# Level products of a gated-linear-attention layer as one 48-column matmul per chunk and head, with VectorE's list, the pace of the small products and the set loads rearranged

**Profiler page.** The page is one execution under the profiler, slowest core; times in us unless marked ns, Lnnn a source line. Parts: engine busy times, 40 slices in busy tenths (PEclk is TensorE's granted clock), DMA queues, the critical chain, the costliest instruction groups (busy, mean ns, idle before and its releaser), DMA issues.

```text
span 722.4 us, 31412 instructions
## 1 busy us (share of the span) xinstructions
PE 635.0 (88%) x14728; PEld 346.4 (48%) x14728; DVE 461.5 (64%) x736; ACT 230.9 (32%) x320; POOL 189.4 (26%) x150
## 2 busy tenths in 40 slices
PE   0899979998889789979798999889899969899987
PEld 0445434444444445545454555455455545455543
DVE  5878878589995955395659870648993373853031
ACT  3654444435331332313311233321123321123341
POOL 1126233242111111114601121531121253121252
PEclk9999998999998879989999999999999989999999
DMA  9553454500132610004501000721000010100012
GB/s 274 186 201 108 145 213 147 175 30 30 60 119 88 253 43 5 4 4 157 197 4 63 4 5 4 273 82 63 4 4 5 4 61 3 63 5 4 5 39 78
DMA packets 33329, 57.95 MB, mean 80 GB/s; under 512 B 4784, under 2 KB 13104, under 8 KB 32176
## 3 DMA queue, kind: packets, MB, share of 16 engines
q1 hardware_dynamic: 29792, 55.65, 22.0%
q10 hardware_dynamic: 3408, 0.31, 0.4%
HBM read 37.07 MB, written 18.87 MB: 77 GB/s over the span
## 4 chain that ended last, share of the span: by engine, by line
PE 63%; DVE 23%; issue 8%; POOL 3%; ACT 2%; DMA 1%; DVEq 0%; SPq 0%; POOLq 0%; ACTq 0%
PE gla L972 16%; PE acc L940 15%; PE two L926 14%; PE gla L914 5%; PE acc L952 4%; PE two L914 4%; DVE qblk L788 2%; DVE qm L811 2%; DVE qm L803 2%; PE acc L972 2%; DVE st L630 1%; DVE Qd L696 1%; DVE Kd L697 1%; POOL hid L447 1%; PE gla L901 1%
## 5 line engine op out<-in xcount | busy, mean ns | idle before, releaser
L474 POOL TENSOR_TENSOR hh<-hid,hh 128x512 f16<-128x512 f32 x64 | 76.9, 1202 | 343.0 <-ACT hh L601 343.0
L940 PE MATMUL acc<-wdn,hh 128*128 128x512 bf16 x512 | 130.2, 399 | 0.5 <-issue 0.4
L926 PE MATMUL two<-X,wup 128*128 128x512 f16 x512 | 123.2, 385 | 1.1 <-issue 1.1
L914 PE MATMUL gla<-X,wT 128*128 128x512 f16 x384 | 94.7, 400 | 7.4 <-DVE set L655 7.3
L914 PE MATMUL two<-X,wT 128*128 128x512 f16 x384 | 88.0, 384 | 3.2 <-ACT X L491 1.4
L601 ACT ACTIVATE hh<-hid 128x512 f16<-128x512 f32 x64 | 40.4, 630 | 149.4 <-PE acc L940 149.4
L594 ACT ACTIVATE hid<-two,bup 128x512 f32<-128x512 f32 x64 | 44.0, 687 | 127.0 <-PE two L926 127.0
L940 PEld LDWEIGHTS acc<-wdn,hh 128*128 128x128 f16 x512 | 47.3, 101 | 54.2 <-issue 9.8
L926 PEld LDWEIGHTS two<-X,wup 128*128 128x128 bf16 x512 | 46.1, 99 | 51.2 <-issue 4.0
L447 POOL TENSOR_TENSOR hid<-ynT,qblk 128x1024 f32<-128x1024 f32 x16 | 31.5, 1969 | 137.5 <-DVE qblk L793 137.5
L914 PEld LDWEIGHTS gla<-X,wT 128*128 128x128 f16 x384 | 37.9, 102 | 53.1 <-DVE set L655 8.0
(11 more groups left out here) (139 smaller groups left out, 954.4 us busy)
## 6 DMA issues: line engine op xcount, KB each, us to landing
qkav_far<-set SPq DMA_DIRECT2D x8, 1024.0 KB, 6.2
wT<-qkav_far SPq DMA_DIRECT2D x8, 1024.0 KB, 9.5
nat<-in_L_attn_x_dram SPq DMA_DIRECT2D x8, 512.0 KB, 6.7
ynT<-in_L_ffn_up_kernel_dram SPq DMA_DIRECT2D x8, 512.0 KB, 4.1
ynT<-n_L_ffn_down_kernel_dram SPq DMA_DIRECT2D x8, 512.0 KB, 3.5
set<-qkav_far SPq DMA_DIRECT2D x4, 1024.0 KB, 10.0
nat<-in_L_attn_x_dram SPq DMA_DIRECT2D x16, 256.0 KB, 2.9
out_dram<-nat SPq DMA_DIRECT2D x16, 256.0 KB, 2.9
```

What stands on the lines that cost most here:

```text
L474: nc.gpsimd.tensor_tensor(hh[:, n % 2, 1, :], hid[:, n % 2, :], hh[:, n % 2, 0, :], ALU.subtract).then_inc(h_lo, 1)
L914: last = nc.tensor.matmul(proj_bank[m][:], w[:, a, :], X[o % 2][:, b, t, :], start=(t == 0 and (a, b) == (0, 0)), stop=(t == DT - 1 and a ...
L926: last = nc.tensor.matmul(two[f % 2][:], wup[:, t, f * P:(f + 1) * P], X[g % 2][:, b, t, :], start=(t == 0 and b == 0), stop=(t == DT - 1 ...
L940: last = nc.tensor.matmul(acc[j][:], hh[:, f % 2, b, j * P:(j + 1) * P], wdn[:, f, :], start=(f == 0 and b == 0), stop=(f == FT - 1 and b ...
```

**Timings so far.**

- time, median of 3 runs: 727.66 us (726.95 to 729.54)
- the profiled execution: 724.22 us, span 722.4 us
- TensorE busy (matmul): 635.0 us, 88%
- VectorE busy: 461.5 us, 64%
- ScalarE busy: 230.9 us, 32%
- GpSimd busy: 189.4 us, 26%
- chain that ended last: PE 63%, DVE 23%, issue 8%, POOL 3%
- matmuls of all kinds: 14728
- mean granted TensorE clock: 0.957 of full speed
- VectorE predicated copy PSUM to A, 128x256 elements: 428 ns (L750), 433 ns (L754)
- VectorE predicated copy PSUM to A, 128x512 elements: 724 ns (L742)
- VectorE reciprocal, 128x512 elements: 3346 ns (L696), 3294 ns (L697)

**Reference program.**

```python
def step(S, inp):                      # per batch, head and time step; S is 32 x 32
    qt, kt, vt, gt = inp
    S = S * jnp.exp(gt)[..., None] + kt[..., None] * vt[..., None, :]
    yt = jnp.einsum('bhk,bhkv->bhv', qt, S)
    return (S, yt)
...
g = jax.nn.log_sigmoid(x @ Wg.T)
o = _layernorm(y, gamma, beta) @ Wo.T
...
x = gelu(mxfp4_matmul(inputs, q_up, s_up) + up_bias)
x = mxfp4_matmul(x, q_dn, s_dn) + down_bias
...
x = x + attention(xn) + ffn(xn)
```

**Patch.** The two level products are computed as one: per chunk and head a single stationary K operand (24 of 32 rows in use) against 48 columns of Q (24 + 8 + 16) in place of two matmuls of 16 columns. A bank holds 8 chunks, so a tile needs two banks in place of one, and three predicated copies per bank in place of two per tile. Pieces per group go from 48 to 40, with the rate from 1.4 to 1.17. VectorE's list is reordered, products of the first half of group 0 are put inside the projections, and the loads of a set are split by tile and issued at separate points.

```diff
-PARTS = {"Ad": 2, "Al": 4, "U": 2, "Y": 4}
-FIRST_RATE, RATE = 1.4, 1.4
-STATES_GAP, NORM_GAP = 3, 4
+PARTS = {"Ad": 2, "Al": 1, "U": 2, "Y": 4}
+FIRST_RATE, RATE = 1.5, 1.17
+FIRST_GAP, STATES_GAP, NORM_GAP = 3, 4, 4
...
-        first = pieces("Ad", g, 1)
-        queue += first[:2] + [("R1", g, 1, 0)] + first[2:] + [("R2", g, 1, 0)] if g else first + [("R2", g, 1, 0)]
+        levels = pieces("Al", g, 1)
+        queue += pieces("Ad", g, 1) + levels[:2] + [("R2", g, 1, 0)] + levels[2:]
         queue += [("S", g, 0, 0)] if g else []
-        queue += [("D", g + 1, 0, 0)] if more else []
-        queue += pieces("Al", g, 1)
-        queue += [("I", g + 1, 0, 0)] if more and g else []
         queue += pieces("U", g, 1) + [("S", g, 1, 0)]
-        queue += [("I", g + 1, 0, 0)] if more and not g else []
-        queue += [("R1", g + 1, 0, 0)] if more else []
+        queue += [("D", g + 1, 0, 0), ("I", g + 1, 0, 0)] if more else []
+        queue += [("R1", g + 1, 0, 0)] if more and g else []
...
-            queue += pieces("Ad", g + 1, 0) + [("R2", g + 1, 0, 0), ("D", g + 1, 1, 0)]
-            queue += pieces("Al", g + 1, 0) + [("I", g + 1, 1, 0)]
-            queue += pieces("U", g + 1, 0)
+            levels = pieces("Al", g + 1, 0)
+            queue += [] if g else [("R1", 1, 0, 0)]
+            queue += pieces("Ad", g + 1, 0) + levels[:2] + [("R2", g + 1, 0, 0)] + levels[2:]
+            queue += [("D", g + 1, 1, 0), ("I", g + 1, 1, 0), ("R1", g + 1, 1, 0)] + pieces("U", g + 1, 0)
...
-        todo = min(todo, 2) + rate
+        todo = min(todo, 1) + rate
...
             sp.wait_ge(proj, 16 * G)
-            load_set(1)
+            load_set(1, 0)
+            sp.wait_ge(up_mm, 3)
+            load_set(1, 1)
             for g in range(G):
+                if g == 0:
+                    for dt in (2, 3):
+                        sp.wait_ge(up_mm, 4 * dt - 1)
+                        load_set(1, dt)
                 if g + 2 < G:
                     sp.wait_ge(y_T, 4 * (g + 1))
-                    load_set(g + 2)
+                    load_set(g + 2, 0)
...
+            def levels_of_8(g, hf):
...
+                chain.mark(nc.vector.tensor_tensor(kl[:, :, 0:24], blocks(of(k, hf), C)[:, :, 0:24], blocks(suf[:], C)[:, :, 0:24],
+                                                   ALU.mult))
+                chain.mark(nc.vector.tensor_tensor(ql[:, :, :, 0:8], q16[:, :, :, 8:16], p16[:, :, :, 8:16], ALU.mult))
+                link(nc.vector.tensor_copy(block1[:], blocks(of(pre, hf), C)[:, :, 15:16]))
+            def levels_of_16(g, hf):
...
+                link(nc.vector.tensor_tensor(ql[:, :, 1, 8:24], blocks(of(q, hf), C)[:, :, 16:32], blocks(of(pre, hf), C)[:, :, 16:32],
+                                             ALU.mult))
+                nc.vector.tensor_tensor(ql[:, :, 0, 8:24], ql[:, :, 1, 8:24], block1[:].to_broadcast([P, 2 * NCH, 16]),
+                                        ALU.mult).then_inc(qk_l, 1)
...
+            def weights_out_levels(g, i):
+                dt, chunks = i // 2, slice(i % 2 * (NCH // 2), (i % 2 + 1) * (NCH // 2))
+                wait_apart(dve, (a_l, 8 * g + i + 1), (a_d_out, 4 * g + dt + 1))
...
+                chain.mark(move(8, 0, 24))
                 wait_apart(dve, (dve_step, chain.now()))
+                chain.mark(move(24, 24, 8))
+                wait_apart(dve, (dve_step, chain.now()))
+                move(16, 32, 16).then_inc(a_l_out, 1)
...
                     statistics(n, x_in, lambda j: 32 * (n + 1))
+                    v_transposed(r)
                     normalise(n)
...
+                if r == 15:
+                    states(0, 0)
+                if r % DT != 1 or r // DT + 1 >= G:
+                    v_transposed(r)
+                if r == 11:
+                    in_block(0, 0)
                 if r == 15:
                     decays(0, 1)
-                v_transposed(r)
-                if r == 15:
-                    states(0, 0)
...
-                for c in chunks_of("Al", part):
-                    r, h = slice(C * c, C * (c + 1)), slice(16 * c, 16 * (c + 1))
-                    tiles(bank[:, h], K8[:, l, r], Q8[:, l, h])
-                    last = tiles(bank[:, TG // 2 + 16 * c:TG // 2 + 16 * (c + 1)], K16[:, l, r], Q16[:, l, h])
+                for n in range(NCH // 2):
+                    c = i % 2 * (NCH // 2) + n
+                    last = tiles(bank[:, n * LEVEL_COLS:(n + 1) * LEVEL_COLS], Kl[:, dt % 2, C * c:C * (c + 1)],
+                                 Ql[:, dt % 2, LEVEL_COLS * c:LEVEL_COLS * (c + 1)])
+                last.then_inc(a_l, 1)
...
+            def first_half(r, m, n):
+                if r == 13 and m < 2:
+                    weights_in_block(0, m, n)
+                if r == 14 and n:
+                    weights_levels(0, m)
+                if r == 15 and m < 2:
+                    chunk_states(0, m, n)
...
+                    if t == 1:
+                        first_half(r, m, 0)
+                last.then_inc(proj, 1)
+                first_half(r, m, 1)
```

More of the change, by code:

```diff
@@ L83, in pieces @@
     def pieces(kind, g, hf):
-        return [(kind, g, dt, p) for dt in (2 * hf, 2 * hf + 1) for p in range(PARTS[kind])]
-    queue = [("I", 0, 1, 0), ("R1", 0, 1, 0), ("gap", 2, 0, 0)] + pieces("Y", 0, 0)
+        n = 4 if kind == "Al" else 2
+        return [(kind, g, i, p) for i in range(n * hf, n * hf + n) for p in range(PARTS[kind])]
+    queue = [("I", 0, 1, 0), ("R1", 0, 1, 0), ("gap", FIRST_GAP, 0, 0)] + pieces("Y", 0, 0)
     for g in range(G):
         more = g + 1 < G
-        first = pieces("Ad", g, 1)
-        queue += first[:2] + [("R1", g, 1, 0)] + first[2:] + [("R2", g, 1, 0)] if g else first + [("R2", g, 1, 0)]
+        levels = pieces("Al", g, 1)
+        queue += pieces("Ad", g, 1) + levels[:2] + [("R2", g, 1, 0)] + levels[2:]
         queue += [("S", g, 0, 0)] if g else []
-        queue += [("D", g + 1, 0, 0)] if more else []
-        queue += pieces("Al", g, 1)
-        queue += [("I", g + 1, 0, 0)] if more and g else []
         queue += pieces("U", g, 1) + [("S", g, 1, 0)]
-        queue += [("I", g + 1, 0, 0)] if more and not g else []
-        queue += [("R1", g + 1, 0, 0)] if more else []
+        queue += [("D", g + 1, 0, 0), ("I", g + 1, 0, 0)] if more else []
+        queue += [("R1", g + 1, 0, 0)] if more and g else []
         queue += pieces("Y", g, 0) if g else [("gap", STATES_GAP, 0, 0)]
@@ L142 @@
 MAIN = schedule()
-EARLY = [(kind, 0, dt) for kind in ("Ad", "Al", "U") for dt in range(2)]
+EARLY = [(kind, 0, i) for kind, n in (("Ad", 2), ("Al", 4), ("U", 2)) for i in range(n)]
 BANK_TURN = [item[:3] for item in MAIN if item[0] in ("Ad", "Al", "U", "Y", "yT", "hT", "qb") and item[3] == 0]
 ROUNDS = G * DT
+LEVEL_COLS = 24 + 8 + 16
+MASK_COLS = C + LEVEL_COLS
 LATE = 15
@@ L188, in layer_kernel @@
         idb = sb("idb", [P, P], BF16)
-        msk = sb("msk", [P, 64], U8)
+        msk = sb("msk", [P, MASK_COLS], U8)
         half = sb("half", [P, NT], F32)
@@ L208, in layer_kernel @@
         Kd = sb("Kd", [P, 2, TG], F32)
[L209 to L212, removed]
+        levels = sb("levels", [P, 2 * TG + 2 * NCH * LEVEL_COLS], F32)
+        Kl = levels[:, 0:2 * TG].rearrange("p (a n) -> p a n", a=2)
+        Ql = levels[:, 2 * TG:].rearrange("p (a n) -> p a n", a=2)
+        block1 = sb("block1", [P, 2 * NCH, 1], F32)
+        wo_stage = levels[:, 0:DT * D].rearrange("p (t d) -> p t d", t=DT)
+        msk_stage = levels[:, DT * D:DT * D + MASK_COLS]
         KT = sb("KT", [P, 2, TG], F32)
@@ L244, in layer_kernel @@
         q_in = sem("q_in")
-        set_in = [sem(f"set_in{i}") for i in range(2)]
+        set_in = [[sem(f"set_in{i}{hf}") for hf in range(2)] for i in range(2)]
         X_in = [sem(f"X_in{i}") for i in range(2)]
@@ L317, in bank_of @@
             if (kind, g, i) in EARLY:
-                return acc[2 * i]
+                return acc[i % 2 * 2]
             return gla[BANK_TURN.index((kind, g, i)) % 2]
@@ L395, in _, with load_set @@
                     sp.dma_start(qkav_far[ORDER[o] - 1, dt], target(o, dt)).then_inc(far[dt], 16)
[L397 to L400, removed]
+            def load_set(g, dt):
+                sp.wait_ge(far[dt], 48)
+                sp.dma_start(sets[g % 2][:, :, dt, :], qkav_far[g - 1, dt]).then_inc(set_in[g % 2][dt // 2], 16)
             sp.wait_ge(proj, 16 * G)
-            load_set(1)
+            load_set(1, 0)
+            sp.wait_ge(up_mm, 3)
+            load_set(1, 1)
             for g in range(G):
+                if g == 0:
+                    for dt in (2, 3):
+                        sp.wait_ge(up_mm, 4 * dt - 1)
+                        load_set(1, dt)
                 if g + 2 < G:
                     sp.wait_ge(y_T, 4 * (g + 1))
-                    load_set(g + 2)
+                    load_set(g + 2, 0)
                 for j in range(NT):
@@ L411, in _ @@
                 if g + 2 < G:
+                    load_set(g + 2, 1)
```

(104 more changed lines are left out.)

29 lines of the change are left out of this document (11 added, 18 removed).

**Estimate beforehand.** From 270 us on TensorE's list was taken to set the end. The terms, in us: 728 - 15 - 3 - 4 - 6 - 2 + 5 = 703, with 691 to 716 as the range.

**Outcome.** New time over old: 0.9664, so faster.

The changed kernel takes 703.17 us (median of 4 runs, 700.16 to 707.55) against 727.64 us for the kernel before (726.95 to 729.54): 24.5 us less, ratio 0.9664 with a 95% interval of 0.9608 to 0.9721.

What follows compares the result with a forecast made beforehand.

Steps and rivals of the forecast that it cites:

- The price of a level matmul: Level products on TensorE: paid per instruction, 48 columns between 11.7 and 17.6 ns; saves 15 us, plus 3 in the first part.
- The step that failed: idle time: TensorE's idle time: 4 us less for v's transpose, 6 us less for unexplained holes, 5 us more for new waits.
- new waits: Level banks change hands twice as often between only two banks, behind 3.3 us reciprocals: 5 us taken back.
- The transpose of v: VectorE's transpose of v, put ahead of the decays: 4 us saved of TensorE's 7.3 us idle for it.
- The set loads: Splitting the 4 MB set loads: 6 us saved of TensorE's 24.5 us of idle time the profile does not explain.
- VectorE's copies: Three copies per bank, 0.85 us for each of 56 banks against 0.86 for 28: some 24 us more, where VectorE idles.
- Clock: TensorE's granted clock: 2 us saved because clock is not lost after the holes.
- The strongest way to a slower kernel: TensorE waits about 1 us at each of 56 level banks, 56 us lost against 30 won, near 755 us; slower overall 0.04.

**Why the prediction was right in its total and wrong in several of its terms.**

The kernel was forecast at 703 us and took 703.2. The main cause was named: halving the number of level matmuls takes 17.6 us of TensorE's busy time, 47.4 us down to 29.8, out of 24.5 us measured. The hit to 0.2 us is luck all the same. In the two profiled executions, 22.2 us apart, the level products gave 17.6 us (18 forecast), the other matmuls about 5.5 us (2 forecast, as clock), and idle time gave nothing, about 0.9 us more (5 less forecast). The runs of the changed kernel spread from 700.2 to 707.6 us. And one condition of the gain was not seen as such.

**The price of a level matmul.** The forecast took the price to be per instruction up to 32 columns, put 48 columns between 11.7 and 17.6 ns, and counted 15 + 3 us. Measured, one of 48 columns takes 14.5 ns (26.0 us for 1792), which saves 15.2 + 2.4 us. The busy times of two kinds overlap a little where they meet; counted from each start to the next, the level matmuls went from 44.4 to 28.7 us, 15.7 us less. Issuing the 48 columns as two matmuls of 24 put the busy time back to 47.3 us and cost 36.7 us in all, so it is mostly the instruction that is paid for. The Trainium skill's page TensorE: Matmul & The Clock Gate, section Back-to-back issue gap, gives one flat number of cycles for 1 to 64 columns, with a floor of about 25 ns. By that rule the width is free; the trace agrees from 16 to 32 columns (11.5, 11.7 and 11.7 ns for 16, 24 and 32), but not up to 48 (14.5 ns), and all of these small float32 matmuls on 32x32 tiles lie below the floor.

**The step that failed: idle time.** The forecast took off 4 us for TensorE's wait for the transpose of v and 6 us for unexplained holes, and added 5 us for new waits, a net gain of 5 us. Measured, TensorE's idle time did not fall: 87.4 us before, about 88 after. Holes of the kind "issue" fell by about 13 us over all lines, and waits for VectorE at the attention products rose by as much, from 10.7 to 23.9 us. So the 5 us for new waits was 13. The 24.5 us of holes that the forecast put inside the level products stand at all 32x32-tile products together; at the level products of the second part they were 10.4 us.

**The transpose of v.** With the first part put back as it was, the kernel took 703.35 us: the 4 us are worth nothing at the end, because group 0 gave them back.

**The set loads.** The 6 us for holes beside a 350 GB/s load were near in size and wrong in reason. With a set's loads issued together again the kernel took 711.1 us, 8 us more, but the unexplained idle time stayed at 17 us, TensorE was as busy beside the load as without the grouping (11.3 against 10.9 of 15 us), and it waited longer for VectorE.

**VectorE's copies.** The forecast counted 56 banks of copies against 28, some 24 us more. The trace has 28 banks against 14 in the second part (three copies each, 84 in all, against 14 pairs), and the copies took 24.2 us against 12.1, so 12 us more. VectorE's busy time did rise by 25.9 us, but the other half lies in its products, some of which became more costly and some of which ran slower.

**Clock.** 2 us were counted, and matmuls that did not change took some 5.5 us less, at a granted clock of 0.957 and then 0.968. That the clock gave them is likely and not shown: with the set's loads issued together, at 0.964, the feed-forward and output products took 297.9 us (127.2, 122.1 and 48.6), no less than the 297.1 us of the kernel before.

**The strongest way to a slower kernel was real.** The forecast named it: level banks change hands twice as often between only two banks, 1 us lost at each of 56, about 755 us. With the attention items in the order of before, the kernel takes 750.3 us. That the figure is so near is luck too, since the loss is made up in another way: TensorE stands 5.5 to 12.3 us in each of seven half groups, 62 us together, until VectorE, behind its work for the next half, empties a level bank; and the granted clock falls to 0.50 in the hole that was looked at, where 64 level matmuls then take 1.50 us in place of 0.88. The forecast priced that as a risk and did not see that the new order, which puts the copies of the first two level banks ahead of that work, is what averts it. The order is no gain in itself:

| | items in the old order | items in the new order |
|---|---|---|
| 4096 level matmuls of 16 columns | 727.5 us | 740.0 us |
| 2048 level matmuls of 48 columns | 750.3 us | 703.2 us |

The upper row is the kernel before and that kernel with nothing but the order changed, which ran on another chip, where the kernel before took 730.6 us; in the lower one pace, loads and first part are those of the change. The new order alone makes the kernel 9 us slower than the kernel before on the same chip, the new products in the old order make it 23 us slower, and both together make it 24.5 us faster.

What stays open: why splitting the 48 columns costs twice the busy time that it adds (holes inside runs of small matmuls, up to 4.7 us, have no cause in the trace), why loads issued together make VectorE late in group 1, and what the pace of 1.17 pieces is worth by itself, which was not run. The pace was never put back with the new products, so part of the 23 us may come from a pace that suits the old order badly.

**What to carry to other kernels.**

Small tiled matmuls of up to 32 columns were paid for by their number here, and 48 columns cost only a quarter more: fusing them can pay even where it fills more PSUM. Then look at who empties the banks, because with banks that change hands twice as often the long items ahead of a copy in VectorE's list became holes of TensorE. Time the fusion together with the order that frees the banks, since each alone may look like a loss. An idle time that the profile gives no releaser for can still be a wait for a PSUM bank: set the two engines' lists side by side and see whose end it meets.

**What the runs showed of the hardware that was not expected.**

Going from 32 to 48 columns raises a 32x32-tile matmul in float32 from 11.7 to 14.5 ns, while 16, 24 and 32 columns cost nearly the same (11.5, 11.7 and 11.7 ns).

Some VectorE products take more than twice as long beside a GpSimd operation. In the changed kernel VectorE's list shows two products of the same size as their neighbour taking 1.64 us in place of 0.69:

```profile
467.30 1.64 DVE L698 TENSOR_TENSOR set<-set 128x512 f32<-128x512 f32 x1
468.98 1.64 DVE L681 TENSOR_TENSOR suf<-suf,set 128x512 f32<-128x512 f32 x1
470.65 0.69 DVE L683 TENSOR_TENSOR set<-set 128x512 f32<-128x512 f32 x1
```

and GpSimd's list in that stretch ends at 470.07 us, before the fast one starts:

```profile
464.04 6.03 POOL L495 TENSOR_TENSOR nat<-nat,row 128x512 f32<-128x512 f32 x4
```

All 16 products of this size that took over 1 us in the changed kernel overlap a GpSimd operation, but not every product beside one is slow: at 326.45 us one took 0.68 us inside a GpSimd operation that ran from 325.61 to 328.15 us. Late keys and late copies are VectorE's, so part of the new waits may come from there; no run took GpSimd's work away to show it.
